# Order of exponentials, g copies and the first softmax shift in the g projections of a non-local plus attention kernel

## The edit

Two orders are changed; no operation is added, dropped or resized. On ScalarE each projection step now has its `exponent1` ahead of the bias and the copy of g. In the last g step VectorE makes the first tile's shift ahead of `split_g(4)`, `pool_g(7)` and the sixth block's `row_max`, where it came between the pool and that `row_max`. TensorE turns it ahead of the sixth block's energies, where it came after them and after the seventh g's transpose. ScalarE copies the turned row ahead of the last two g copies.

```diff
--- before.py
+++ after.py
@@ -559,6 +559,8 @@
                 nc.scalar.copy(wxh[:], psum[:, 2, 0:C]).then_inc(wx_hi, 1)
 
             for i, (kind, p) in enumerate(PROJECTIONS):
+                for e in blocks_at(i - 1):
+                    exponent1(e)
                 if kind == "tp" and p < NT:
                     theta_hi(p)
                 if i >= 1 and PROJECTIONS[i - 1][0] == "tp":
@@ -576,10 +578,8 @@
                     weight_x_hi()
                 if g_at(i - 2) is not None:
                     turned_g_hi(g_at(i - 2))
-                for e in blocks_at(i - 1):
-                    exponent1(e)
+            shift_row(0)
             turned_g_hi(NC - 2)
-            shift_row(0)
             turned_g_hi(NC - 1)
             for e in range(EARLY - 1, AHEAD - 1):
                 exponent1(e)
@@ -948,10 +948,11 @@
                     weight_x_product()
                 if g_at(i - 2) is not None:
                     turn_g(g_at(i - 2))
+                if (kind, p) == PROJECTIONS[-1]:
+                    turn_shift(0)
                 for e in blocks_at(i):
                     energies1(e)
             turn_g(NC - 2)
-            turn_shift(0)
             turn_g(NC - 1)
             for e in range(EARLY, AHEAD):
                 energies1(e)
@@ -1225,6 +1226,8 @@
                     tt(ol[:, cols], o_half(h), oh[:, cols], ALU.subtract).then_inc(o_lo, 1)
 
             for i, (kind, p) in enumerate(PROJECTIONS):
+                if (kind, p) == PROJECTIONS[-1]:
+                    make_shift(0)
                 if g_at(i - 3) is not None:
                     split_g(g_at(i - 3))
                 if kind == "tp":
@@ -1243,8 +1246,6 @@
                 if (kind, p) == WEIGHT_X_STEP:
                     output_bias()
                     weight_x_lo()
-                if (kind, p) == PROJECTIONS[-1]:
-                    make_shift(0)
                 for e in blocks_at(i):
                     row_max(e)
             split_g(NC - 3)
```

## What the kernel has to compute

```python
# per image, x1 = output of layer 0, N = 4096 pixels, M = 1024 pooled pixels
theta  = conv1x1(x1, theta_w) + theta_b            # 32 x N
phi    = maxpool2(conv1x1(x1, phi_w) + phi_b)      # 32 x M
g      = maxpool2(conv1x1(x1, g_w) + g_b)          # 128 x M
attn   = softmax(theta.T @ phi, axis=-1)           # N x M
out    = gamma * conv1x1(g @ attn.T, out_w) + x1
```

## Baseline

| | |
|---|---|
| time, median of 3 | 195.86 us (195.85 to 196.61) |
| the profiled execution's own time | 195.63 us |
| its span, slowest core (core 3) | 193.8 us |
| spans of the other cores | 191.6 to 193.1 us |
| busy: PE, VectorE (DVE), ScalarE (ACT), GpSimd | 174.7, 135.3, 108.8, 28.2 us |
| core 3, window 118 to 131 us of 13 | PE 12.08, DVE 11.12, ACT 8.33 us busy, granted clock 1.00 |
| core 3, window 131 to 136 us of 5 | PE 3.24, DVE 4.31, ACT 4.15 us busy, clock 1.00 |
| core 3, window 136 to 142 us of 6 | PE 5.41, DVE 4.71, ACT 5.22 us busy, clock 0.72 |
| the same window, core 1 | PE 4.31, DVE 5.76, ACT 4.63 us busy, clock 1.00 |
| core 3, start of the sixth block's energies | 130.93 us |
| core 3, the four VectorE operations of the first shift | 131.71 to 132.34 us |
| core 3, one `split_g` on VectorE; one `bias_g`, one `turned_g_hi` on ScalarE | 0.28; 0.40, 0.25 us |

### Profiler output for the unedited kernel

How to read it: one execution, slowest core, us unless ns; L and a number is a source line. 1 busy time by engine, 2 the same in 40 slices (tenths; PEclk the granted TensorE clock), 3 DMA queues, 4 the chain that set the end, 5 groups by cost and what they waited for, 6 DMA issues and landing times.

```text
span 193.8 us, 2972 instructions; the slowest of 8 cores (191.6 to 193.8 us)
## 1 busy us (share of the span) xinstructions
PE 174.7 (90%) x1108; PEld 151.2 (78%) x1108; DVE 135.3 (70%) x222; ACT 108.8 (56%) x196; POOL 28.2 (15%) x58
## 2 busy tenths in 40 slices
PE   0779999999999999999999999986979889699993
PEld 0779999999999899999967668662657568478992
DVE  1166577467787698698355996888798898655644
ACT  5244563347546845674353975678878956536310
POOL 1000100000000000000020354000324422524320
PEclk9999999999999999999999999999699999999999
DMA  6899999999999992000000152000000004214133
GB/s 134 262 312 314 329 356 323 316 312 295 284 311 333 317 308 101 3 0 0 0 0 3 41 129 101 0 3 2 3 0 0 0 17 115 87 54 114 49 112 108
DMA packets 11230, 26.87 MB, mean 139 GB/s; under 512 B 1232, under 2 KB 2896, under 8 KB 11216
## 3 DMA queue, kind: packets, MB, share of 16 engines
q1 hardware_dynamic: 11216, 26.68, 43.9%
HBM read 24.32 MB, written 2.10 MB: 136 GB/s over the span
## 4 chain that ended last, share of the span: by engine, by line
PE 71%; DVE 12%; ACT 8%; DMA 4%; issue 3%; SPq 0%; DVEq 0%; ACTq 0%
PE psum L622 10%; PE psum L602 8%; PE psum L604 8%; PE psum L603 8%; PE psum L623 7%; PE psum L624 7%; PE psum L625 4%; DMA in_ring<-in_xT 4%; ACT psum L523 3%; PE psum L861 3%; PE psum L829 3%; PE psum L653 2%; PE psum L658 2%; DVE xT L1059 2%; DVE pT L1215 2%
## 5 line engine op out<-in xcount | busy, mean ns | idle before, releaser
L622 PE MATMUL psum<-xT 128*128 128x258 f32 x128 | 45.4, 355 | 7.8 <-DVE xT L1056 4.9
L1059 DVE TENSOR_TENSOR xT<-in_ring,xT 128x1024 fp32r<-128x1024 f32 x31 | 37.5, 1222 | 17.8 <-ACT xT L443 17.8
L443 ACT CAST xT<-in_ring 128x1024 fp32r<-128x1024 f32 x31 | 32.2, 1054 | 11.6 <-DMA in_ring<-in_xT 11.6
L623 PE MATMUL psum<-xT 128*128 128x258 f32 x128 | 37.7, 295 | 0.0
L624 PE MATMUL psum<-xT 128*128 128x258 f32 x128 | 37.6, 293 | 0.0
L622 PEld LDWEIGHTS psum<-xT 128*128 128x128 f32 x128 | 25.8, 201 | 8.4 <-issue 4.8
L625 PE MATMUL psum<-xT 128*128 128x130 f32 x128 | 29.7, 232 | 0.0
L623 PEld LDWEIGHTS psum<-xT 128*128 128x128 f32 x128 | 26.0, 203 | 0.1
L383 POOL TENSOR_SCALAR pT<-expT 128x1024 fp32r<-128x1024 f32 x16 | 19.0, 1190 | 47.4 <-ACT expT L542 47.4
L624 PEld LDWEIGHTS psum<-xT 128*128 128x128 f32 x128 | 25.7, 201 | 0.0
L625 PEld LDWEIGHTS psum<-xT 128*128 128x128 f32 x128 | 25.6, 200 | 0.0
(11 more groups left out here) (187 smaller groups left out, 322.1 us busy)
## 6 DMA issues: line engine op xcount, KB each, us to landing
in_ring<-in_xT SPq DMA_DIRECT2D x31, 512.0 KB, 11.1
xl<-in_x SPq DMA_DIRECT2D x8, 512.0 KB, 11.6
xadd<-in_x SPq DMA_DIRECT2D x4, 512.0 KB, 5.5
out_y<-ostage SPq DMA_DIRECT2D x6, 256.0 KB, 3.2
in_ring<-in_xT SPq DMA_DIRECT2D x2, 256.0 KB, 2.8
out_y<-ostage SPq DMA_DIRECT2D x4, 128.0 KB, 2.0
wgtT<-in_wgtT SPq DMA_DIRECT2D x1, 256.0 KB, 10.6
theta<-theta SPq DMA_DIRECT2D x4, 64.0 KB, 2.0
```

Source lines behind the costliest of these rows:

```text
L443: nc.scalar.copy(xT_hi(n), xt_in[:, n % XRING]).then_inc(tr_hi, 1)
L622: nc.tensor.matmul(gram_bank(b, GRAM_C)[:, 0:SYMW], own[:, 0:P], own[:, 0:SYMW], start=first, stop=last)
L623: nc.tensor.matmul(gram_bank(b, GRAM_A)[:, 0:SYMW], low[:, 0:P], own[:, 0:SYMW], start=first, stop=False)
L1059: tt(xT_lo(n), xt_in[:, n % XRING], xT_hi(n), ALU.subtract).then_inc(tr_lo, 1)
```

## Expected

No engine was taken as full; a loop of waits sets the pace. The sixth exponential comes 1.3 us earlier, of which 1.25 us off 195.86 gives 194.6 us, within 193.9 to 195.4.

## Measured

The kernel now needs 1.3% less time.

The changed kernel takes 193.57 us (median of 4, 193.46 to 194.07) against 196.18 us (median of 4, 195.85 to 196.61) for the kernel before beside it: ratio 0.9865 with a 95% interval of 0.9831 to 0.9898, so 2.6 us or 1.35% faster. The forecast was 194.6 us, 1.25 us off the 195.86 us of the kernel before. Executions that were disturbed on one die are left out of all ratios and counts, not out of the medians.

The account below looks back on a forecast made before the run.

Parts of the forecast that it names:

- the path: From the g steps through the second pass and attention to the end: sixth exponential 1.3 us earlier, 1.25 us off the time.
- the clock: TensorE's clock behind the sixth block: no term in the sum, only a slower case of 197.2 us with more cores brought down.
- The 0.2 us of slip: Fifth block's energies: allowance for later g copies and splits on nearly full VectorE, moving their start from 127.5 to 127.7 us.
- The last step: Fifth to sixth energies: maximum 2.0 us, shift 0.6, split 0.3, turning about 0.5; sixth energies near 131.1, 0.2 us later.
- the sixth exponential follows its row maximum at once: Sixth block on ScalarE: maximum ends at 133.1 us and the exponential follows, 1.3 us earlier than 134.43.
- all of it is kept: From the sixth exponential through second pass and attention: nearly all of the 1.3 us should last to the end, taken as 1.25.
- the risk on the slower side: Late copies and splits hold projections' banks and TensorE's idle lowers the clock: 197.2 us; slower by over 0.5% had chance 0.07.
- the idle second ahead of the sixth block: TensorE ahead of the sixth block's energies: idle for about 1 us, which in the slower case lowers the clock on more cores.

## Review

### Why the prediction missed: the path was nearly right, the clock was not in the sum

The changed kernel was 2.6 us faster, twice the 1.25 us of the forecast. The main cause is the exponentials' new place on ScalarE, ahead of the bias and the copy of g: moved alone, it gave a ratio of 0.9848 to the kernel before, with both orders it was 0.9839 in the same comparison. It acts in two ways. The path from the g steps into the attention is 1.6 us shorter on every core, and TensorE's clock falls to half behind it on fewer cores, which makes up about 1.0 us. The forecast priced only the first.

**The path, 1.6 us, forecast 1.25.** The forecast was that the exponentials no longer stand behind the bias and copy of g, that every second block's energies no longer wait for a PSUM slot, and that the fifth block's energies come 1.5 us earlier, less 0.2. The mechanism was right. They come 7.81 us after the first's instead of 9.25: the four steps between them run at 1.95 us each. The 0.2 us of slip, argued from VectorE being nearly full, did not come. The split of g still starts 1.91 us after the energies of the step before it (123.84 - 121.93 us on the slowest core), exactly as in the kernel before: the copy of g that it needs comes later but still ends ahead of it, at 123.66 us.

**The last step, costed about right.** The forecast put 3.4 us between the fifth and the sixth energies, for the shift, the split that frees its bank and the turning; it measures 3.24 (131.03 - 127.79), with TensorE idle for 0.69 us where about 1 was forecast. It said that the sixth exponential follows its row maximum at once; it does, 13.06 us after the first energies against 14.7. The forecast had this exponential 1.3 us earlier and then took 1.25 off the time; measured are 1.6. The 0.2 of slip and 0.15 of this step are the difference, so the path was under-sized by about 0.3 us. From there to the end a core at full clock takes 58.8 to 59.0 us in both kernels, so all of it is kept, as forecast.

**What each order is worth.** With the exponentials alone moved the sixth exponential comes 12.7 us after the first block's energies and the kernel takes 193.94 us, against 193.57 and 193.94 in two comparisons with both orders. With the shift alone moved the distance is 15.5 us and the kernel takes 199.52 us, where the kernel before beside it took 196.96; part of that is two cores that ran at a clock of 0.81 from 149 us on. So the gain is the exponentials', and the earlier shift costs 0.4 us of path beside it (TensorE waits 0.69 us at the turning, ahead of the sixth energies) and 0.85 without it, where a bias that waits 1.61 us holds up the fifth exponential. No gain of the second half of the change shows in the time, which does not tell the kernels with and without it apart.

**The step that failed: the clock.** The forecast named the clock only as the risk on the slower side, that the idle second ahead of the sixth block would bring it down on more cores. In its sum the clock stood at nothing. It went the other way. In the kernel before TensorE falls to half clock behind this stage on 13 of 16 profiled cores, and it is such a core that ends last; in the changed kernel it falls on 5 of 16. A core with two falls or a long one has a mean clock below 0.984. In 20 executions of the kernel before these are 28% of the cores, and the slowest spans average 195.2 us where the cores at 0.995 or more average 192.5. In 8 executions of the changed kernel they are 2%, and 192.0 against 191.0. The rows for this were in the profile of before: its slowest core shows a clock of 0.72 from 136 to 142 us, another core 1.00. I took the kernel's time less the path's gain, as if the slowest core lost the same whatever TensorE does ahead of it.

**The clock by itself.** With both old orders kept and TensorE's waits filled with 11 matmuls that nothing uses, no core of eight fell in this stage, the path stayed at 14.7 us, and the slowest span averaged 193.6 us against 194.6 for the kernel before beside it (ratio of the times 0.995, 0.9923 to 0.9978, which is 0.4 to 1.5 us). About 1.0 us of clock and 1.6 of path make the 2.6 us. That they add up to the tenth is partly luck: they come from different comparisons and chips, and the first is known to half a microsecond. In another comparison, with 20 executions of the kernel before at 195.2 us and four of the changed one at 192.2, the difference of the slowest spans is 3.0 us, 1.6 of it path. The share of the clock thus depends on the executions; the path's does not.

**Left open.** Why the clock falls less often with the changed order, though TensorE still waits up to 0.8 us at a time there, was not taken apart. Its waits in the 15 us from the first energies on add up to 1.7 to 1.8 us, against 1.9 to 2.0 in the kernel before (13 of 16 cores fall), 1.4 with the exponentials alone moved (1 of 8), 2.7 to 2.8 with the shift alone moved (7 of 8) and 0.2 with the waits filled (none of 8). The order fits, but 0.2 us less is little for 5 falls instead of 13, and whether the sum of the waits or one of them counts was not tried. Nor is it known why cores of one kernel with the same waits differ.

### What to carry to other kernels

Where an in-order engine has two kinds of work, put the one that frees a buffer for the bottleneck ahead of the one that has slack, and count the distance between two fixed events on the same core: it showed 1.6 us to a few hundredths, where whole times scatter by 1 us and more. Work moved earlier, like the shift here, pushes back everything it is put ahead of: price the pool, the bias and the exponential that it pushes back, on each engine. And if a program is timed by its slowest core, read the granted clock by stretch on every core before forecasting: behind short waits, 2 us in all here, a core lost up to 2.1 us more by its clock.

### What was not expected of the hardware

TensorE's clock fell to half after a stage in which all its waits were short. In the changed kernel they look like this (the list of waits of core 2 from 119 to 150 us; columns: who waited for whom, total us, times, longest).

```profile
PE psum L861 <- DVE gT L1190: 0.8, 1, 0.8
...
PE psum L842 <- DVE shift L1212: 0.7, 1, 0.7
PE psum L842 <- DVE gT L1190: 0.7, 1, 0.7
PE psum L829 <- ACT psum L523: 0.5, 2, 0.3
PE psum L861 <- ACT theta L534: 0.5, 1, 0.5
```

No matmul waited longer than 0.8 us, only 1.7 of these 3.2 us came ahead of the fall, and this core fell to 0.72 on average between 134 and 140 us, while cores 0, 1, 3, 4, 5 and 6 of the same execution, which ran the same program at the same pace, kept 1.00 there. The Trainium skill, "TensorE: Matmul & The Clock Gate", section "A second HAM failure mode: psum-queue depth-cycling", says that frequent short idles between groups of matmuls can make the clock swing between its two levels; these traces agree, with 0.50 and 1.00 as the levels, four waits of up to 0.6 us in this stage of the kernel before, and 13 of its 16 cores falling.

Work added in such waits paid: 11 matmuls that nothing uses, and 1.0 us off the slowest core. And the effect is uneven: a fall of some 3 us cost a core 0.3 to 1.0 us, one that lasted to 144 us or beyond 2.1 us (60.9 against 58.8). On such a core TensorE was busy 9.2 of the 10 us from 134 to 144 us; on a core of the same execution whose fall ended by 139 us, 7.9.
